# Products without a reader in the pauses of TensorE, in a transformer block on eight cores

**Trace summary.** How to read it: one execution, slowest core, us unless ns; L and a number is a source line. 1 busy time by engine, 2 the same in 40 slices (tenths; PEclk the granted TensorE clock), 3 DMA queues, 4 the chain that set the end, 5 groups by cost and what they waited for, 6 DMA issues and landing times.

```text
span 478.9 us, 6987 instructions; the slowest of 8 cores (474.3 to 478.9 us)
## 1 busy us (share of the span) xinstructions
PE 426.1 (89%) x2598; PEld 202.3 (42%) x2598; DVE 337.9 (71%) x677; ACT 266.6 (56%) x470; POOL 160.7 (34%) x166
## 2 busy tenths in 40 slices
PE   1699889999659889988989889898899999999997
PEld 1348636657334321212222122123265666566656
DVE  5844564845777899999999999976564864344435
ACT  1574246275263455888888888897735322321240
POOL 2997815993325300011010110154123323322240
PEclk9988868888557765999999999999999999999999
DMA  7992000000101133100000000000000000000002
GB/s 211 304 268 59 0 1 1 1 0 1 44 0 32 35 78 95 52 1 23 1 25 25 1 25 0 25 3 1 1 0 1 1 0 1 3 0 1 0 1 88
DMA packets 16595, 16.92 MB, mean 35 GB/s; under 512 B 2865, under 2 KB 15026, under 8 KB 16562
## 3 DMA queue, kind: packets, MB, share of 16 engines
q1 hardware_dynamic: 16406, 16.38, 12.4%
q10 hardware_dynamic: 156, 0.11, 0.1%
HBM read 12.16 MB, written 1.05 MB: 28 GB/s over the span
## 4 chain that ended last, share of the span: by engine, by line
PE 56%; DVE 32%; ACT 5%; issue 3%; DMA 1%; POOL 1%; SPq 1%; DVEq 0%; ACTq 0%; POOLq 0%
PE bank L1110 38%; DVE row_max L1743 24%; PE bank L1214 4%; ACT r L1054 3%; PE bank L1381 3%; PE bank L1124 2%; PE bank L1293 2%; PE bank L1369 2%; DVE r L1650 2%; PE bank L1391 2%; DVE r L1529 1%; PE bank L1168 1%; DVE xT L1549 1%; PE bank L1192 1%; PE bank L1156 1%
## 5 line engine op out<-in xcount | busy, mean ns | idle before, releaser
L1743 DVE TENSOR_REDUCE row_max<-bank 128x1 f32<-128x512 f32 x236 | 142.7, 682 | 2.5 <-PE bank L1293 2.5
L1054 ACT ACTIVATE r<-bank 128x512 f32<-128x512 f32 x256 | 131.2, 599 | 23.0 <-PE bank L1369 22.8
L1293 PE MATMUL bank<-k_stack,q_stack 64*128 64x512 f16 x256 | 84.6, 414 | 3.9 <-issue 1.4
L1369 PE MATMUL bank<-q_stack,k_stack 64*128 64x512 f16 x256 | 76.3, 393 | 12.5 <-ACT r L1054 8.1
L1381 PE MATMUL bank<-r 128*32 128x512 f32 x512 | 69.2, 613 | 2.0 <-ACT r L1054 0.9
L864 POOL TENSOR_TENSOR r<-r 128x512 f16<-128x512 f32 x32 | 37.5, 1172 | 75.7 <-ACT r L1072 74.2
L1065 ACT ACTIVATE r<-bank 128x512 f32<-128x512 f32 x32 | 19.0, 597 | 76.0 <-PE bank L1110 76.0
L1369 PEld LDWEIGHTS bank<-q_stack,k_stack 64*128 64x128 f16 x256 | 18.3, 94 | 87.8 <-ACT r L1054 73.4
L1812 DVE TENSOR_TENSOR r<-r,bank 128x512 f32<-128x512 f32 x32 | 22.0, 686 | 46.3 <-PE bank L1110 45.1
L1110 PE MATMUL bank<-xT,wg_hi 128*128 128x512 f16 x128 | 43.3, 379 | 0.0
L1110 PE MATMUL bank<-xT,wu_hi 128*128 128x512 f16 x128 | 43.3, 379 | 0.0
(11 more groups left out here) (234 smaller groups left out, 707.4 us busy)
## 6 DMA issues: line engine op xcount, KB each, us to landing
k_stack<-in_L_ffn_Wg_dram SPq DMA_DIRECT2D x1, 2048.0 KB, 10.8
q_stack<-in_L_ffn_Wu_dram SPq DMA_DIRECT2D x1, 2048.0 KB, 20.3
q_stack<-r SPq DMA_DIRECT2D x18, 64.0 KB, 2.3
k_stack<-r SPq DMA_DIRECT2D x18, 64.0 KB, 2.2
x_tok<-in_L_attn_x_dram SPq DMA_DIRECT2D x4, 256.0 KB, 4.3
wd_hi<-in_L_attn_w_dram SPq DMA_DIRECT2D x1, 1024.0 KB, 9.8
wd_lo<-in_L_attn_w_dram SPq DMA_DIRECT2D x1, 1024.0 KB, 12.9
r<-in_L_ffn_Wd_dram SPq DMA_DIRECT2D x4, 256.0 KB, 2.7
```

What stands on the lines that cost most here:

```text
L1054: act.activation(probs[:, tile % P_SLOTS, :], col_bank((exp_done, tile + 1))[:], ACT.Exp, scale=SCALE).then_inc(exp_done, 1)
L1293: return pe.matmul(bank[row_bank[n]][:], qs[rows, g, hh % PH, it * P:(it + 1) * P], keys[rows, hh % PH], start=first, stop=last)
L1369: pe.matmul(col_bank((exp_done, tile + 1))[:], ks[rows, g, hh % PH, jt * P:(jt + 1) * P], qs[rows, g, hh % PH, ib * NB:(ib + 1) * NB], sta ...
L1743: dve.tensor_reduce(row_max[:, u % 2, it, hh, jb:jb + 1], bank[row_bank[n]][:], AX_X, ALU.max)\
```

**Timings so far.**

| what | value |
|---|---|
| device time, 3 runs | 482.43 us median (481.93 to 482.69) |
| the profiled execution | 480.63 us, span 478.9 us on its slowest core |
| spans of the 8 cores | 474.3 to 478.9 us |
| mean granted clock, cores 0 to 5 | 0.904 to 0.910 |
| mean granted clock, cores 6 and 7 | 0.946 and 0.950 |
| PE busy / DVE busy / ACT busy | 89% / 71% / 56% |
| chain that ended last | PE 56%, DVE 32%, ACT 5% |

**Reference program.**

```python
x = x + _L0_attn_ref(_layernorm(x), ...)   # linear attention, then a wide FFN:
#   add1 = attn_out + x
#   ln2  = layer_norm(add1, gamma1, beta1)          the second layer norm
#   h    = gelu(ln2 @ w1 + b1)                      256 -> 1024
#   out  = gelu(h @ w2 + b2) + add1                 1024 -> 256
x = x + _L0_ffn_ref(_layernorm(x), ...)    # the narrow FFN:
#   s    = x @ Win + bin_                           256 -> 64
#   h    = relu(s[..., None] * W1 + b1)             16 values for each of the 64
#   g    = einsum('btmh,mh->btm', h, W2) + b2
#   out  = g @ Wout + bout                          64 -> 256
x = x + _L1_attn_ref(_layernorm(x), ...)   # latent q/k/v, 16 heads, softmax attention
x = x + _L1_ffn_ref(_layernorm(x), ...)    # 8 experts with a router
```

**Change tried.** PE gets a function that multiplies an identity with 512 columns of a weight into bank 7, where the next product with a start flag overwrites it. It is called in nine places: twice around the transposes of the second norm, and seven times in the narrow FFN and up to the second half's output products. In all 38 products are added.

```diff
+            def keep_array_busy(products):
+
+                for _ in range(products):
+                    pe.matmul(bank[7][:], ident16[:], wkv0[0][:, 0, :], start=True, stop=True)
+
+            pe.wait_ge(attT0_done, 4)
+            keep_array_busy(8)
             transposes(NORM_FFN, 0)
             pe.wait_ge(split_1.done, 1)
+            keep_array_busy(5)
             hidden_ffn(0)
...
             out_ffn(3, 1)
+            keep_array_busy(4)
             expand_out(0)
+            keep_array_busy(5)
             transposes(NORM_EXPAND, 1)
+            keep_array_busy(1)
             expand_in(1)
-
+            keep_array_busy(8)
             transposes(NORM_PROJECT, 0)
+            keep_array_busy(4)
             latent(0)
+            keep_array_busy(3)
             expand_out(1)
             keys(0)
             queries(0)
```

**Forecast.** TensorE was taken to bound the wide FFN, then from about 113 to 145 us a chain of small VectorE passes with short TensorE pieces. 482.4 - 1.8 - 1.0 + 0.4 gave 480.0 us, range 477.2 to 483.0.

**After the run.** Faster: a run takes 0.75% less time than it did.

The changed kernel takes 478.28 us (median of 7 runs, 478.05 to 480.52), the kernel before 482.47 us (7 runs, 481.93 to 482.8). The ratio is 0.9925, with a 95% interval of 0.9904 to 0.9945: 4.2 us faster by the medians, 3.6 us by the ratio. The profiled execution took 478.05 us, span 476.3 us on its slowest core, against 480.63 and 478.9 before, so the two traces differ by 2.6 us.

What follows compares the result with a forecast made beforehand.

Steps and rivals of the forecast that it cites:

- The first stretch: Second norm: holding clock 0.81 saves 1.6 us on the first half's 48 hidden products, 0.4 on four transposes; counted nine tenths, 1.8 us.
- The second stretch: Narrow FFN: at 0.81 transposes give 0.75 us, last output products 1.4, keys some 0.3; pauses stay, so four tenths, 1.0 us.
- four tenths: Share of the narrow FFN's possible clock gain counted, because pauses stay before the transposes and the last output products: 1.0 us.
- the full term: Narrow FFN's whole gain at 0.81: transposes 0.75 us, last output products 1.4 (from 3.78 us), keys behind them some 0.3.
- What came back: Filler batches at half clock (0.43 us each) outlast their pauses, as five behind the first output products (2.15 us): about 0.4 us lost.
- The way to a loss: Busier array keeps the 0.81 cap for 20 us more of the attention bursts: costs 3 to 4 us, 483.5 us; slower 0.16.

**Why the prediction was right, and where a step was off.**

The kernel got faster by 4.2 us (482.47 to 478.28 us, ratio 0.9925 with an interval of 0.9904 to 0.9945), by the mechanism that was forecast: TensorE is kept from falling to half of its 2.4 GHz clock in two pauses. The forecast was 480.0 us with a range of 477.2 to 483.0. The main cause is shown by taking it apart on two other chips: with the products around the second norm alone the mean span of the eight cores fell by 2.7 us, with those of the narrow FFN alone by 1.4 us, and with both by 4.1 us (the last from three runs, good to about 1.5 us). With products of 32 columns instead of 512, all instructions and waits kept, the clock fell in both stretches, the ratio was 0.9976 (interval 0.9950 to 1.0002) and the mean span fell by 0.7 us; that much of the gain is not tied to the clock by any run. The forecast gain was 2.4 us, and the two traces differ by 2.6; but the terms inside were off and in part cancelled, and the forecast had nothing for the rest of the 4.2.

**The first stretch (second norm and the hidden products behind it), forecast at 1.8 us: right.** The eight products in front of the second norm's transposes took 2.27 us of a wait of 2.44 us, delayed nothing, and the 48 hidden products of the first half went from 14.21 to 12.78 us in the chain. From the transposes to the end of these products the trace shows 1.8 us less. The Trainium skill has the mechanism in "TensorE: Matmul & The Clock Gate", section "What's actually happening": the gated clock is the state of rest, and activity releases it. The trace agrees: the granted clock in the 2 us from 60 us went from 0.65 to 0.81.

**The second stretch (the narrow FFN), forecast at 1.0 us of a possible 2.45: the step that missed.** I had argued that the pauses that stay would let the clock fall all the same, and counted four tenths. Pauses of 0.6 to 1.34 us stayed between the batches. On six of the first chip's eight cores, the slowest among them, the clock read 0.81 throughout; on two it fell for some 4 us in the middle and was back before the last output products. Those went from 3.78 to 2.39 us, the 1.4 us of the full term, on all eight cores to the same length, and by the second half's key products the stretch had brought 1.9 us. Nearly the full term should have been counted.

**What came back: 0.4 us forecast, 0.7 us measured, elsewhere.** I expected batches at half clock to outlast their pauses. On six cores of the first chip no batch ran at half clock in the narrow FFN; on the two where one did, it delayed nothing (14.80 us from the transposes to the last output products, as on the slowest core). Instead the work after the stretch lost time: the query products of the second half ran from 155.5 us at half clock (the granted clock from 156 to 160 us is 0.60, before it was 0.81), which made them and the value products behind them 1.15 us longer (4.90 to 6.05 us). A wait of 0.54 us for a DMA behind them was gone, and the lead went from 3.4 us to 2.8 us at the softmax bursts. So the second stretch netted 1.2 us in the trace, where 1.0 less 0.4 was forecast. What makes the clock fall there was not tried. The eight cores of the changed kernel price it: from the first score tile to the first tile of the bursts the three that kept 0.81 took 23.6 us, the five that fell to half clock 24.3 to 24.4. Nor is it peculiar to the change: before, one core at half clock there took 24.3 us too. With both or either part of the products on the other two chips it was 22.8 to 23.1 us on cores at full clock and 24.2 to 24.3 us on two capped at 0.81, where it fell as well (0.61 and 0.62 from 158 to 162 us).

**The rest of the 4.2 us is outside the two traces.** They differ by 2.6 us, because the profiled execution of the kernel before, 480.63 us, was 1.8 us under the median of its runs. The metric is the slowest of eight cores, and before the change the cores lost and regained their clock at different moments: their 48 hidden products took 11.7 to 14.4 us, after it 12.6 us on all eight. On a second chip the slowest core of the kernel before lay on average 3.2 us above the mean of the eight; with the whole change it lay 1.4 us above it on the first chip and, on a third, 1.8 us (2.6 before there). That a narrower spread adds to the gain fits these numbers; no run isolates it, and in the one execution of the kernel before whose core spans are known on the first chip, the slowest lay 1.4 us above the mean too.

**The way to a loss did not come.** I had put 483.5 us on a cap of 0.81 that lasts into the attention bursts. After the change all eight cores had full clock from 192 to 240 us; before, two of them had 0.84 there. Earlier the cap did reach further in the changed kernel's trace: all eight cores read 0.81 in the wide FFN, where two of them had read 1.00 before. Whether the change does that or the cap varies by itself is open: in another run of the changed kernel two cores went without it (mean clocks 0.971 and 0.975).

**What to carry to other kernels.**

Look at the granted clock beside every pause of TensorE on the critical chain, and price the work behind the pause at both levels; work without a reader cost nothing here where it ended before the wait did. It is worth placing in two kinds of places: in the pause, so that the clock does not fall, and directly behind a pause that cannot be filled, so that the clock is back before the next piece of the chain. With a pause of 3.72 us left open, the four products behind the transposes that follow it brought the clock back in time (last output products 1.9 us on all eight cores of one chip); with every later batch gone as well, the same piece took 3.7 us on all eight of another. Do not judge by the length of a pause alone: with pauses of 1.02 and 0.63 us one core lost its clock, and another with the same pauses kept it. In a metric of the slowest of eight, average over all cores to see an effect of 1 us.

**What the runs showed of the hardware.**

- The granted clock reads 1.00, 0.81 or 0.50 where it stands still over a stretch. The Trainium skill, in "TensorE: Matmul & The Clock Gate", section "Seeing it yourself", tells of a peak-current limiter at 13/16 that takes a whole die once three of its cores run dense products. The level agrees (0.81). The reach does not in these runs: pairs of cores were capped while the other pair of the same die was not. One run of the changed kernel had mean clocks of 0.971 and 0.975 on cores 0 and 1 (spans 469.8 and 469.4 us) beside 0.925 and 0.926 on cores 2 and 3 (476.0 and 476.1 us). The cap is worth about 6 us there, more than the change.
- Chips differ in it: on the first one 96% of the core spans of the changed kernel had a mean clock under 0.93, on the other two at most about 8% of any kernel with the change or a part of it.
- Full clock opens a pause of its own, with or without the change. At 0.81 PE has no pause in front of the third norm's first transposes; at full clock it waits 4.7 us there for VectorE, and the clock falls. The kernel before on core 6, then the whole change on the third chip with its clock:

```profile
98.83 1.51 PE L1124 MATMUL bank<-ident,r 128*128 128x128 f32 x6 [4.71 <-DVE r L1529]
```

```profile
97.42 1.94 PE L1124 MATMUL bank<-ident,r 128*128 128x128 f32 x8 [4.72 <-DVE r L1542]
```

```profile
92.00:96.00 4.00, 0.70 (x4) 1.00 0.00 0
96.00:100.00 4.00, 2.58 (x12) 0.57 0.00 0
```

  From the transposes behind the first hidden half to these, a core at full clock took 27.0 us and one at 0.81 26.4 us, in every kernel. So the full clock brings nothing in this stretch, and what the first stretch gains passes through it undiminished. No product without a reader was tried in this pause.
